# Banded attention of layer 0 on row strips of four heads, with the mask cut by GpSimd

**Trace summary.** How to read it: one execution, slowest core, us unless ns; L and a number is a source line. 1 busy time by engine, 2 the same in 40 slices (tenths; PEclk the granted TensorE clock), 3 DMA queues, 4 the chain that set the end, 5 groups by cost and what they waited for, 6 DMA issues and landing times.

```text
span 575.2 us, 6432 instructions; the slowest of 8 cores (558.8 to 575.2 us)
## 1 busy us (share of the span) xinstructions
PE 471.4 (82%) x2299; PEld 311.7 (54%) x2299; DVE 338.1 (59%) x533; ACT 263.2 (46%) x658; POOL 215.7 (37%) x144
## 2 busy tenths in 40 slices
PE   0188899999999985553778567999899899999996
PEld 0147554554455431110464545888687677887775
DVE  3256434576555767768386525666566666776653
ACT  0174333344454421040244124566477776766653
POOL 0345121142232311101089499309600099399100
PEclk9997555999999998766698858899899999999999
DMA  7701000000000000000000000000000000000000
GB/s 222 167 0 40 0 0 1 0 1 1 0 2 1 1 0 0 0 2 0 0 1 0 2 0 0 1 1 1 1 2 1 0 1 0 2 1 1 1 1 19
DMA packets 3823, 6.81 MB, mean 12 GB/s; under 512 B 528, under 2 KB 2896, under 8 KB 3408
## 3 DMA queue, kind: packets, MB, share of 16 engines
q1 hardware_dynamic: 3216, 5.19, 3.5%
q10 hardware_dynamic: 576, 1.20, 0.8%
HBM read 6.13 MB, written 0.26 MB: 11 GB/s over the span
## 4 chain that ended last, share of the span: by engine, by line
PE 65%; DVE 16%; ACT 6%; POOL 5%; DMA 4%; issue 3%; ACTq 0%; DVEq 0%; POOLq 0%
PE pair L1112 55%; PE pair L1374 5%; PE pair L1201 4%; DMA row<-rtab 4%; DVE probs L951 2%; DVE red L957 1%; ACT probs L653 1%; POOL fp_w L504 1%; PE pair L1384 1%; DVE big L848 1%; DVE probs L927 1%; ACT L653 1%; DVE tmp L771 1%; ACT pt_hi L661 1%; PE pair L1133 1%
## 5 line engine op out<-in xcount | busy, mean ns | idle before, releaser
L1054 DVE TENSOR_TENSOR pt_lo<-pair,pt_hi 128x512 fp32r<-128x512 f32 x80 | 53.9, 689 | 41.9 <-ACT pt_hi L661 41.9
L1112 PE MATMUL pair<-work,big 64*128 64x256 f32 (+1 forms) x256 | 73.5, 437 | 4.0 <-DVE tmp L873 2.2
L452 POOL TENSOR_TENSOR probs<-probs,rdn 128x512 f32<-128x512 f32 x32 | 36.0, 1124 | 107.1 <-DVE rdn L913 107.1
L1112 PEld LDWEIGHTS pair<-work,big 64*128 64x128 f32 x256 | 52.1, 223 | 38.7 <-issue 24.8
L661 ACT ACTIVATE pt_hi<-pair 128x512 fp32r<-128x512 f32 x80 | 46.2, 597 | 54.6 <-PE pair L1374 54.6
L1037 DVE TENSOR_REDUCE nm<-pair 128x1 f32<-128x1024 f32 (+1 forms) x64 | 52.3, 817 | 15.1 <-PE pair L1112 15.1
L922 DVE TENSOR_TENSOR probs<-probs,cst 128x512 f32<-128x512 f32 x32 | 23.4, 731 | 63.1 <-PE pair L1112 62.1
L590 ACT ACTIVATE probs<-pair,nmx 128x128 f32<-128x128 f32 x128 | 45.4, 368 | 28.7 <-DVE nmx L908 28.7
L653 ACT ACTIVATE probs<-pair,nm 128x1024 f32<-128x1024 f32 (+1 forms) x64 | 50.8, 793 | 8.5 <-DVE nm L1037 8.4
L1112 PE MATMUL pair<-probs,val 128*32 128x512 f32 x128 | 49.0, 773 | 5.1 <-DVE probs L951 5.1
L1112 PE MATMUL pair<-pt_hi,vhl 128*128 128x256 f32 (+2 forms) x128 | 49.7, 405 | 2.6 <-DVE pt_lo L1054 2.6
(11 more groups left out here) (234 smaller groups left out, 946.0 us busy)
## 6 DMA issues: line engine op xcount, KB each, us to landing
wts<-wtab SPq DMA_DIRECT2D x1, 1216.0 KB, 12.8
hw<-head_w SPq DMA_DIRECT2D x1, 1024.0 KB, 16.3
wo<-wo_t SPq DMA_DIRECT2D x2, 512.0 KB, 20.1
cst<-ctab ACTq DMA_DIRECT2D x1, 523.0 KB, 13.0
xs<-x SPq DMA_DIRECT2D x1, 512.0 KB, 7.8
wv<-wv_t SPq DMA_DIRECT2D x1, 512.0 KB, 20.2
wts<-wtab ACTq DMA_DIRECT2D x1, 384.0 KB, 16.5
row<-rtab ACTq DMA_DIRECT2D x1, 256.0 KB, 20.9
```

The source lines that it names most:

```text
L452: pool.tensor_tensor(p[:, :, :], p[:, :, :], rdn[:, s % 4, :].unsqueeze(2).broadcast_to([P, GH, P]), ALU.mult).then_inc(win_norm.sem, 1)
L1054: dve.tensor_tensor(pt_lo[n % NPT][:, P:5 * P], t_bank(p, g), pt_hi[n % NPT][:, P:5 * P], ALU.subtract).then_inc(t_lo, 1)
L1112: return pe.matmul(o, lhsT, rhs, start=start, stop=stop, **kw)
```

**Starting point.**

- time, median of 3 runs: 572.02 us (571.4 to 573.23)
- profiled execution, span of the slowest core: 575.2 us
- spans of the 8 cores: 558.8 to 575.2 us
- PE busy: 471.4 us (82%)
- DVE busy: 338.1 us (59%)
- ACT busy: 263.2 us (46%)
- POOL busy: 215.7 us (37%)
- first score matmul result taken by DVE: 47.7 us
- end of the last sum of the banded attention, on DVE: 207.4 us
- granted TensorE clock in slices 5 to 7 of 40 (58 to 101 us): 0.5
- granted TensorE clock in slices 8 to 14: 0.9

**Task.**

```python
scores = jnp.einsum('bhnre,bhnse->bhnrs', qb, kc) / np.float32(np.sqrt(E))
r = jnp.arange(W)[:, None]
s = jnp.arange(2 * W)[None, :]
band = (s >= r + 1) & (s <= r + W)        # the 128 keys that end at the query
scores = jnp.where(mask[None, None], scores, jnp.float32(-1e+30))
attn = jax.nn.softmax(scores, axis=-1)
out = jnp.einsum('bhnrs,bhnse->bhnre', attn, vc)
```

**Patch.** Queries and keys are split into a high part and a remainder in fp32r. Two stacks `qst` and `kst` are filled by 48 DMAs from SBUF to SBUF: a strip of 32 partitions holds the high, low and high (high, high and low) parts of one head, and a fourth row of zero, so one fp32r matmul over 32 partitions gives a head's scores. The masked queries go. A unit is again 4 heads of one query block.

The scores are computed twice. Once by queries (`unit_scores`), for the maximum. The negated maxima of a block are split, transposed and added in TensorE (`ones_r` times `negm`) to the scores by keys (`unit_keys`), so that one exponential of 128x1024 on ScalarE gives the transposed probabilities, undivided and unmasked. GpSimd zeroes what lies outside the band by two `affine_select` instructions. The value product (`unit_values`) uses stationary tiles with a column of ones, which gives the sum of the probabilities with the products; the division comes at the end, after a transpose, and the result is transposed back (`attT`). The scores, transposed scores and maxima share three PSUM pairs in a ring. The loads of layer 1's weights (`hw`, `wv`, `wo`) wait until the last transposed scores are done, as the split parts lie in their place. The value bias is added by 16 small instructions and 2 larger ones in place of 2. The core of the diff (`MASK_ON_PE` is False):

```diff
+def unit_head(u, a):
+    return 4 * (2 * (u // 2) + a % 2) + 2 * (u % 2) + a // 2
+V_ONE = [9 * u + 8 if u < 3 else 8 for u in range(4)]
...
+def ring_order():
+    out = []
+    for k in range(NU + 8):
+        if k < NU:
+            out.append(("S", k))
+        if 0 <= k - 6 < NU:
+            out.append(("T", k - 6))
+        if k % 4 == 0 and 4 <= k <= NU:
+            out.append(("M", k // 4 - 1))
+    return out
...
+            def stack(dst, src, piece, chunk):
+                at = slice(2 * P * chunk, 2 * P if chunk == 0 else L)
+                for g in range(4):
+                    sp.dma_start(dst[piece:P:4, g, at].bitcast(F32), src[32 * g:32 * g + 32, at].bitcast(F32))\
+                        .then_inc(stack_in[chunk], 16)
+            sp.wait_ge(stack_zero, 2)
+            for chunk in range(2):
+                if chunk == 0:
+                    sp.wait_ge(split_hi, 1)
+                stack(qst, q_hi, 0, chunk)
+                stack(qst, q_hi, 2, chunk)
+                if chunk == 0:
+                    sp.wait_ge(split_hi, 2)
+                stack(kst, k_hi, 0, chunk)
+                stack(kst, k_hi, 1, chunk)
+                if chunk == 0:
+                    drained(sp, 0, "qa")
+                stack(qst, q_lo, 1, chunk)
+                if chunk == 0:
+                    drained(sp, 0, "ka")
+                stack(kst, k_lo, 2, chunk)
+            for chunk in range(2):
+                sp.wait_ge(stack_in[chunk], 16 * 24)
+            sp.wait_ge(*win_st(0, NU))
...
+                for i in range(NU):
+                    if i in (12, 18, 24):
+                        mask_queries((i - 12) // 6)
+                    if not MASK_ON_PE:
+                        pool.wait_ge(*win_exp(b, i + 1))
+                        p = pt[i % 4]
+                        if i >= 4:
+                            pool.affine_select(p[:, :, 0, :], p[:, :, 0, :], pattern=[[0, 4], [-1, P]], base=-1,
+                                               channel_multiplier=1, compare_op=ALU.is_ge, fill=zero_reg)
+                        pool.affine_select(p[:, :, 1, :], p[:, :, 1, :], pattern=[[0, 4], [1, P]], base=0,
+                                           channel_multiplier=-1, compare_op=ALU.is_ge, fill=zero_reg)\
+                            .then_inc(win_cut.sem, 1)
                 for n in range(3, T):
...
+                def evac_num(n):
+                    act.wait_ge(*win_pv(b, 4 * n + 4))
+                    act.activation(num[:, n, :, :].rearrange("p k c -> p (k c)"), bank(6 + n % 2)[:, 0:2 * C], ACT.Copy)\
+                       .then_inc(num_in.sem, 1)
+                for k in range(NU + 8):
+                    if k % 4 == 0 and 4 <= k <= NU:
+                        n = k // 4 - 1
+                        act.wait_ge(*max_tr(b, n + 1))
+                        act.activation(negm[n % 2][:, :, :].rearrange("p g q -> p (g q)"), unit_psum("M", n)[:, 0, :],
+                                       ACT.Copy).then_inc(max_in.sem, 1)
+                    i = k - 6
+                    if 0 <= i < NU:
+                        act.wait_ge(*win_st(b, i + 1))
+                        if i >= 4:
+                            act.wait_ge(*win_pv(b, i - 3))
+                        S = unit_psum("T", i)[:, :, :].rearrange("p b (g h q) -> p (b g) h q", g=2, h=2)
+                        p = pt[i % 4]
+                        if i < 4:
+                            act.activation(p[:, :, 1, :], S[:, :, 1, :], ACT.Exp, scale=WIN_SCALE)\
+                               .then_inc(win_exp.sem, 1)
+                        else:
+                            act.activation(p[:, :, :, :].rearrange("p a h q -> p (a h q)"),
+                                           S.rearrange("p a h q -> p (a h q)"), ACT.Exp, scale=WIN_SCALE)\
+                               .then_inc(win_exp.sem, 1)
+                    if k >= 11 and (k - 11) % 4 == 0 and (k - 11) // 4 < T - 1:
...
+                for k, job in enumerate(("qa", "ka")):
+                    dve.wait_ge(split_hi, k + 1)
...
+                            at = unit_head(u, gi) * E0
+                            dve.tensor_tensor(vaug[u][:, 4 * k:4 * k + 4, gi::2, V_AT[u]:V_AT[u] + E0],
+                                              m[:, :, at:at + 16].rearrange("p t (a e) -> p t a e", e=E0),
+                                              row[:, R_BV + at:R_BV + at + 16].rearrange("p (a e) -> p a e", e=E0)
+                                              .unsqueeze(1).broadcast_to([P, 4, 2, E0]), ALU.add)
+                    dve.tensor_tensor(val[:, 4 * k:4 * k + 4, :], m[:, :, C:2 * C],
+                                      bcm(row[:, R_BV + C:R_BV + 2 * C], 4), ALU.add).then_inc(by_v.sem, 1)
                 def beside_window(s):
...
+                def unit_max(i):
+                    n = i // 4
+                    S = unit_psum("S", i)[:, :, :].rearrange("p b (g k) -> p (b g) k", g=2)
+                    dve.wait_ge(*win_scores(b, i + 1))
+                    own[0] += 1
+                    dve.memset(poke[:, i % 4:i % 4 + 1], 0.0).then_inc(v_own, 1)
+                    before = S[:, :, 0:P] if n else bcm(neg[:, :], 4)
+                    link(dve.copy_predicated(S[:, :, P:2 * P], bcm(cst[:, C_JGT:C_JGT + P].bitcast(I32), 4), before))
+                    dve.tensor_reduce(wmax[:, n % 2, i % 4, :], S[:, :, P:2 * P], X, ALU.max, negate=True)\
                        .then_inc(win_max.sem, 1)
...
+                def split_max(n):
+                    dve.wait_ge(*win_max(b, 4 * n + 4))
+                    if n:
+                        dve.wait_ge(*max_tr(b, n))
+                    else:
+                        dve.wait_ge(mex_zero, 1)
+                    nm = wmax[:, n % 2, :, :].rearrange("p (G t) (s i) -> p G (t s) i", G=2, s=2)
+                    hi, lo = (mex[:, :, k::32].rearrange("p (G i) w -> p G w i", G=2) for k in range(2))
+                    link(dve.tensor_copy(hi.bitcast(F32R), nm))
+                    dve.tensor_tensor(lo.bitcast(F32R), nm, hi.bitcast(F32R), ALU.subtract).then_inc(max_split.sem, 1)
+                def divide(h):
+                    dve.wait_ge(*num_tr(b, h + 1))
+                    m = flat(h).rearrange("p (t c) -> p t c", t=4)
+                    ts = slice(4 * h, 4 * h + 4)
+                    dens = m[:, :, 0:C].rearrange("p t (a c) -> p t a c", a=4)[:, :, :, 8:27:9]
+                    link(dve.reciprocal(rdn[:, ts, :, 0:3], dens))
+                    link(dve.reciprocal(rdn[:, ts, :, 3], m[:, :, C + 8::32]))
+                    for u in range(4):
+                        at = V_AT[u] + (C if u == 3 else 0)
+                        src = m[:, :, at - at % C:at - at % C + C].rearrange("p t (a c) -> p t a c", a=4)
+                        for gi in range(2):
+                            to = unit_head(u, gi) * E0
+                            ins = dve.tensor_tensor(
+                                tmp[:, ts, to:to + 16].rearrange("p t (a e) -> p t a e", e=E0),
+                                src[:, :, gi::2, at % C:at % C + E0],
+                                rdn[:, ts, gi::2, u].unsqueeze(3).broadcast_to([P, 4, 2, E0]), ALU.mult)
+                    ins.then_inc(att_tok.sem, 1)
...
+                for i in range(NU + 1):
+                    if i < NU:
+                        unit_max(i)
+                    if i % 4 == 0 and i:
+                        split_max(i // 4 - 1)
+                    beside_window(i)
+                for h in range(2):
...
+                def ring_free(kind, i):
+                    k = RING[kind, i]
+                    if k < 3:
+                        drained(pe, b, ("ktok", "xnT", "v0")[k])
+                        return
+                    kind, i = RING_AT[k - 3]
+                    pe.wait_ge(*{"S": win_max, "T": win_exp, "M": max_in}[kind](b, i + 1))
+                def unit_pairs(i):
+                    u = i % 4
+                    for gi in range(2):
+                        for si in range(2):
+                            yield gi, si, 2 * (u // 2) + gi, slice(32 * (2 * (u % 2) + si), 32 * (2 * (u % 2) + si) + 32)
+                def unit_scores(i):
+                    n = i // 4
+                    ring_free("S", i)
+                    if i == 0:
+                        pe.wait_ge(stack_in[0], 16 * 24)
+                    if n == 2 and i % 4 == 0:
+                        pe.wait_ge(stack_in[1], 16 * 24)
+                    o = unit_psum("S", i)
+                    lo = 0 if n else P
+                    for gi, si, g, rows in unit_pairs(i):
+                        ins = mm(o[:, si, gi * 2 * P + lo:(gi + 1) * 2 * P], qst[rows, g, n * P:(n + 1) * P],
+                                 kst[rows, g, (n - 1) * P + lo:(n + 1) * P], start=(gi == 0), skip_group_check=True)
+                    ins.then_inc(win_scores.sem, 1)
+                def transpose_max(n):
+                    ring_free("M", n)
+                    pe.wait_ge(*max_split(b, n + 1))
```

(159 more changed lines are left out.)

170 lines of the change are left out of this document (49 added, 121 removed).

**After the run.** Run time went down by 6.6%.

The kernel after takes 534.87 us (median of 4 runs, 534.31 to 535.25) against 572.62 us before (median of 4 runs); the ratio is 0.9337, 95% interval 0.9296 to 0.9377. It is 6.6% faster. One of the four runs before, at 589.32 us, was a slow one, and the ratio goes by the fast runs alone. The profiled execution spans 532.5 us on its slowest core, 526.0 to 532.5 us over the cores.

What follows compares the result with a forecast made beforehand. The prediction took TensorE to bound the banded attention. From 572 us it took 44 for that stage and 3 for the work ahead of it, giving 525 us, 80% range 500 to 556, with chance 0.90 of faster.

Steps and rivals of the forecast that it cites:

- That TensorE bounds the stage, and the stage's length: Banded attention: bound by TensorE, the whole stage to take 116 us in place of 160, 44 less.
- GpSimd was priced at 2.25 us a unit: Banded attention: two GpSimd selections of 128x512 per unit, each 1.12 us like its product of that size.
- The time of a unit: Banded attention: about 2.5 us of TensorE work per unit, 2.75 us with waits between engines, 88 us for 32.
- Filling, draining and the division: Banded attention: filling the pipeline 9 us, draining 5, second transpose and division before the linear attention 6.
- The clock, the step that failed: Banded attention: the low granted clock at the start was to cost 8 us.
- a danger of 560 us: Banded attention: clock stays at 0.5 because TensorE pauses more, about 3.8 us a unit, kernel 560 us; no separate chance.
- The wait for the maxima: Banded attention: not priced separately; waits between engines were included in the 2.75 us a unit.
- The start: Ahead of the banded attention: masked queries (5.8 us) leave VectorE, stack DMAs and split value additions cost some; 3 us less.
- Layer 1 and what lies between: After the banded attention: layer 1 keeps its time, as its weights still arrive long before use; no term for the stretch between.

**Why the prediction was right in the sum and off in its terms.**

525 us were forecast and 534.9 measured, against 572.6 before. The main cause of the 38 us is the one that was forecast: the banded attention is bound by TensorE, and the change cuts TensorE's time for four heads and one query block from 8.3 to 2.9 us at half clock, and from 4.35 to 1.64 us at full clock. The stretch from the first scores to the first mask of the linear attention shrank from 162.7 to 121.9 us. Two parts carry this. With the scores read as fp32 instead of fp32r, a unit of four heads and one query block took 7.8 us of TensorE at half clock, nearly the 8.3 of before, and the kernel 661.6 us. With the value products put on one strip of columns, they took 1.86 us instead of 0.57 at full clock. That the sum came out so near is in part luck, as the points on the unit and on the clock show.

The Trainium skill's page "TensorE: Matmul & The Clock Gate" (section "Why this matters for your kernels") says that products with narrow outputs run at once when each lies on its own strip of columns, 2.38 times faster on three strips. The 3.3 times on four strips here, for products of 128 columns, agree with it.

Point by point:

- **That TensorE bounds the stage, and the stage's length.** 116 us were forecast in place of 160, up to the last division. It took from 47.1 to 166.3 us, 119 us. GpSimd was priced at 2.25 us a unit, close behind, and measured 1.27; putting the mask on TensorE instead made the kernel 7.5 us slower, not faster.
- **The time of a unit, the term that was mis-sized.** 2.75 us were forecast, and 3.43 measured where the pipeline is full. The parts were forecast at 2.5 us from rows at full clock, and are 1.64 there (0.34 for the scores, 0.73 for the transposed ones, 0.57 for the values): priced too high by half. At half clock they are 2.90, and the maxima and the wait for them add 0.53. The price was too high and the clock too low, and the one error made up for most of the other. In the sum, 32 units and 8 us for the low clock made 96 us; from the first transposed scores (56.2 us) to the last (157.1) it took 101, as the first blocks are shorter. Filling, draining and the division were given 20 us and took 18.
- **The clock, the step that failed.** The forecast gave 8 us for a low clock at the start, and kept a clock of 0.5 through the stage as a danger of 560 us. It was 0.5 through nearly the whole stage on all eight cores, and the kernel took 535 us even so. The danger's own sum, 3.8 us a unit, was too high, and its reason, more pauses of TensorE, does not hold either: with the pauses gone the clock was still 0.5. A block of four units with a useless matmul added to each took 11.2 to 11.5 us at full clock, GpSimd's selections included; the kernel after takes 13.7 us without it at half clock. So the clock costs over 2 us a full block, an estimated 15 us over seven.
- **The wait for the maxima.** TensorE waits once a block for VectorE to split the four maxima; the forecast put this into its round 2.75. With the split moved ahead of the next unit's maximum on VectorE, the kernel took 528.9 us, 5.9 less.
- **The start.** 3 us less were forecast ahead of the first scores, 0.6 came. The masked queries went, but the chain there now runs through ScalarE's features and the value additions, and TensorE waits 4.5 us for the latter; the first scores come at 46.4 us.
- **Layer 1 and what lies between.** It was to keep its time. The stretch of the linear attention is 3.4 us longer, which the forecast left out; the transpose back of the attention's result (1.9 us) and its copy (1.0 us) stand in the chain there. Layer 1 is 4.2 us shorter on the slowest core (241.3 to 237.1 us); three of the eight cores still take 241. The granted clock over its first 30 us was 0.78 and had been 0.67. Why was not tested. The two profiled executions differ by 42.7 us and the medians of the runs by 38, so some 5 us of the gap to the forecast lie in no stretch of these two executions.

What holds the clock at 0.5 is open. Pauses that the profile shows are excluded: with the maxima split first, and with the scores in fp32, PE was busy for 57 of 57 us at 0.5. In the kernel before, the clock rose for good on each core at another time between 68 and 101 us. With the value products one after the other on one strip it rose on all eight cores, by 90 us, and stayed at 1.0; the scores lay on their row strips there too, so these alone do not hold it down. It rose for part of the time when full-height matmuls were added, the mask's or useless ones. Which property of the overlapped value products matters was not tested. The same page of the Trainium skill (section "What's actually happening") says that the throttled state is the default and that activity releases it. The runs agree in so far as the clock moved with what TensorE was given to do, but it stayed at 0.5 in two of them although PE shows no pause.

**What to carry to other kernels.**

When the work on TensorE is cut by strips and cheaper types, price the new work at both clocks, and compare old and new at the same one: the fp32 variant looked far slower than before (661.6 against 572.6 us), but at the same clock its unit took a little less (7.8 against 8.3 us). The gain may come with a clock that no longer rises in the stage, as here on all eight cores (0.50 from 75 to 158 us). A busy PE in the profile doesn't tell which clock is granted: read the clock beside it, for every core, before and after. And in a software pipeline look for the small step that one engine does after the large one although another engine waits for it: moving the split of the maxima ahead gave 5.9 us.

**What the runs showed of the hardware that was not expected.**

- Products on four column strips overlapped the same whether neighbours in the program lay on the same strip or on different ones: 1.03 and 1.01 us for sixteen records at half clock.
- With the overlap of the value products taken away the granted clock went from 0.5 to 1.0 on all eight cores, between 60 and 90 us, and the kernel lost only 5.8 us for 1.29 us more per unit at full clock: 540.6 against 534.9 us.
- GpSimd's selection (`affine_select`) took 0.63 us for 128x512 fp32 values in place; its product of that size with a broadcast operand took 1.12 us before.
- Within one kernel the clock went up and down again with the same instructions running: with the mask on TensorE core 1 was at 1.0 from about 79 to 124 us, then at 0.5.
